# Windowed attention on eight cores: TensorE's program as a loop of four-slot steps, evictions of 1024 columns

**Profiler page.** The page is one execution under the profiler, slowest core; times in us unless marked ns, Lnnn a source line. Parts: engine busy times, 40 slices in busy tenths (PEclk is TensorE's granted clock), DMA queues, the critical chain, the costliest instruction groups (busy, mean ns, idle before and its releaser), DMA issues.

```text
span 541.1 us, 31828 instructions; the slowest of 8 cores (530.2 to 541.1 us)
## 1 busy us (share of the span) xinstructions
PE 462.1 (85%) x14074; PEld 348.7 (64%) x14074; DVE 396.7 (73%) x777; ACT 414.3 (77%) x859; POOL 384.8 (71%) x402
## 2 busy tenths in 40 slices
PE   0006989998889999999999999999899999999875
PEld 0003557766677677777777777676677777777764
DVE  2875697866678787887977887697686797696750
ACT  0106889887869888888888899898698889788643
POOL 0003299866959969878878879778678879777881
PEclk9999999998999999999999999999899999999988
DMA  8992553461534452453454345336144535324500
GB/s 203 328 313 83 163 134 85 112 165 51 144 91 128 143 152 80 130 164 88 126 148 114 107 143 160 97 106 191 51 119 120 149 93 164 87 78 138 151 2 32
DMA packets 44169, 69.42 MB, mean 128 GB/s; under 512 B 6016, under 2 KB 39808, under 8 KB 44032
## 3 DMA queue, kind: packets, MB, share of 16 engines
q1 hardware_dynamic: 42336, 66.08, 42.7%
q10 hardware_dynamic: 1696, 1.31, 0.9%
HBM read 24.90 MB, written 4.72 MB: 55 GB/s over the span
## 4 chain that ended last, share of the span: by engine, by line
PE 76%; DMA 7%; issue 6%; POOL 4%; ACT 4%; DVE 2%; SPq 0%; ACTq 0%; DVEq 0%; POOLq 0%
PE ring L769 17%; PE ring L837 13%; PE ring L854 12%; PE ring L818 12%; PE ring L804 12%; PE ring L758 9%; DMA k_sb<-x_ch 6%; POOL probs L373 2%; POOL e_in L354 2%; DVE stats L596 1%; ACT q_sb L477 1%; DMA v_sb<-v_tok 1%; ACT v_tok L501 1%; ACT e_sb L521 1%; POOL e_half L364 0%
## 5 line engine op out<-in xcount | busy, mean ns | idle before, releaser
L354 POOL TENSOR_TENSOR e_in<-s_pos,row_max 128x512 f32<-128x512 f32 x144 | 148.2, 1043 | 42.0 <-DVE row_max L668 38.9
L373 POOL TENSOR_TENSOR probs<-e_sb,row_inv 128x512 f32<-128x512 f32 x144 | 147.4, 1044 | 2.4 <-DVE row_inv L686 2.4
L769 PE MATMUL ring<-xqk,w_qkv 64*64 64x384 f16 x2304 | 121.6, 329 | 9.4 <-issue 8.3
L544 ACT ACTIVATE o_sb<-ring 128x512 f32<-128x512 f32 x144 | 79.2, 611 | 40.5 <-PE ring L837 39.8
L659 DVE TENSOR_TENSOR s_pos<-ring,pos_up 128x512 f32<-128x512 f32 x144 | 92.7, 684 | 13.9 <-PE ring L804 13.0
L501 ACT ACTIVATE v_tok<-ring 128x512 f32<-128x512 f32 x144 | 78.9, 610 | 28.0 <-PE ring L758 17.6
L521 ACT ACTIVATE e_sb<-e_in 128x512 f32<-128x512 f32 x144 | 92.6, 667 | 7.4 <-POOL e_in L354 7.4
L837 PEld LDWEIGHTS ring<-pt_sb,v_sb 64*64 64x64 f32 x4608 | 76.1, 135 | 31.4 <-issue 30.1
L837 PE MATMUL ring<-pt_sb,v_sb 64*64 64x64 f32 x4608 | 85.9, 221 | 10.8 <-issue 9.3
L644 DVE COPY k_sb<-ring 128x384 f32<-128x384 f32 x144 | 71.3, 551 | 31.7 <-PE ring L769 31.6
L668 DVE TENSOR_REDUCE row_max<-s_pos 128x8 f32<-128x512 f32 x144 | 93.3, 676 | 0.0
(11 more groups left out here) (41 smaller groups left out, 323.9 us busy)
## 6 DMA issues: line engine op xcount, KB each, us to landing
v_sb<-v_tok SPq DMA_DIRECT2D x192, 192.0 KB, 3.4
k_sb<-x_ch SPq DMA_DIRECT2D x18, 512.0 KB, 9.0
xv_in<-x_steps SPq DMA_DIRECT2D x24, 192.0 KB, 3.5
xqk_in<-x_pairs SPq DMA_DIRECT2D x12, 384.0 KB, 5.3
res<-x_out SPq DMA_DIRECT2D x24, 192.0 KB, 3.8
out<-y_sb SPq DMA_DIRECT2D x24, 192.0 KB, 3.7
k_sb<-wkv ACTq DMA_DIRECT2D x2, 256.0 KB, 11.0
k_sb<-wq ACTq DMA_DIRECT2D x2, 128.0 KB, 8.9
```

The lines of the kernel that those rows point to most:

```text
L354: pool.tensor_tensor(e_in[:, w], s_pos[:, w], row_max[:, w, :, None].broadcast_to([P, HEADS, L]), ALU.subtract).then_inc(sub_made, 1)
L373: pool.tensor_tensor(probs[:, par, :, w, :], e_sb[:, par, w], row_inv[:, par, w, :, None].broadcast_to([P, HEADS, L]), ALU.mult).then_inc( ...
L769: last = mm(banks_of(use)[st][w * DH:(w + 1) * DH, 0:PAIR_TOK], w_qkv[r, w_part, col:col + DH], xqk[r, pair % 2, x_part, w * PAIR_TOK:(w + ...
```

**Timings so far.**

| what | value |
|---|---|
| time, median of 3 | 536.02 us (534.95 to 539.13) |
| the profiled execution's own span | 541.1 us, slowest of cores 530.2 to 541.1 |
| PE busy | 462.1 us (85%) |
| ACT busy | 414.3 us (77%) |
| DVE busy | 396.7 us (73%) |
| POOL busy | 384.8 us (71%) |
| chain that ended last | PE 76%, DMA 7%, issue 6%, POOL 4%, ACT 4%, DVE 2% |

**Task.**

```python
x = x + attention(_gn(x))          # x: (4, 192, 192, 64), group norm over 32 groups
# attention, on the image rolled by (-4, -4); windows of L = 64 tokens, 8 heads of 64
x_inp = x.reshape(nw, L, c)
q = x_inp @ Wq
k, v = jnp.split(x_inp @ Wkv, 2, axis=-1)
q = q.reshape(nw, HEADS, L, DH) * SCALE      # k and v likewise, without SCALE
sim = jnp.einsum('bhid,bhjd->bhij', q, k) + pos_emb
attn = jax.nn.softmax(sim, axis=-1)
out = jnp.einsum('bhij,bhjd->bhid', attn, v)
out = out.reshape(nw, L, HEADS * DH) @ Wo + bo
```

**Modification.** A step has four slots, so that there are 18 steps. q and k are projected per step, two slices of 256 columns into one place of 1024 columns; x is loaded once per step (before, three times: for q and k, for v, for the residual), the result is added into that same buffer, and the f16 parts, q and k have one place each in place of two. Evictions, the additions of positions, the maxima, subtractions, exps, sums and multiplications go over both windows in one instruction of 1024 columns (q in two of 512), and the half sums on POOL are gone. A slot's 8 transposes of 128x128 become 16 of 64x128 on row halves. All projections of a step stand together at the end of PE's turn, after its scores; transposes and weighted sums of the step before stand at the turn's start. v goes through 32 small transfers per step in place of 8. PE's turn is a hardware loop whose semaphores are counted down at its end; the other engines stay unrolled. The order of PE in a turn, and the place (0 to 3) of each use:

The core of the diff:

```diff
-TILES = 3
+TILES = 4
...
-        xqk_in = sb("xqk_in", [P, QKBUF, PAIR_SIDE])
-        xv_in = sb("xv_in", [P, VBUF, SIDE])
-        xqk = sb("xqk", [P, 2, 2, PAIR_SIDE], F16)
-        xv = sb("xv", [P, 2, 2, SIDE], F16)
-        q_sb = sb("q_sb", [P, 2, SETS, PAIR_TILES, HEADS, L])
-        k_sb = sb("k_sb", [P, 2, SETS, PAIR_TILES, HEADS, L])
+        x_sb = sb("x_sb", [P, XBUF, TILES, EVEN, UNIT_TOK, WIN, HPAIRS])
+        x_norm = sb("x_norm", [P, 2, SIDE])
+        x_f16 = sb("x_f16", [P, 2, TILES, EVEN, UNIT_TOK, WIN, HPAIRS], F16)
+        q_sb = sb("q_sb", [P, SETS, TILES * EVEN * HPAIRS, SLICES, UNIT_TOK])
+        k_sb = sb("k_sb", [P, SETS, SLICES, TILES, EVEN, HPAIRS, UNIT_TOK])
...
-        ring = [[pb(f"ring{i}_{j}", [P, 512]) for j in range(2)] for i in range(PAIRS)]
+        ring = [pb(f"ring{i}", [P, 2, 512]) for i in range(PAIRS)]
```

More of the change, by code:

```diff
@@ L63 @@
[L63 to L76, removed]
-def ring_uses(steps):
[L81 to L117, removed]
@@ L120, in build, with uses_of_turn @@
-def build(nc, x_ch, x_pairs, x_steps, x_out, wq, wkv, wo, bo, pos, out):
-    STEPS = x_out.shape[0]
-    PAIRS_OF_STEPS = STEPS // 2
+FIRST_OF_HALF = (1, 2)
+LAST_OF_HALF = (0, 3)
+LAST_OF_STEP = 3
+V_READ_BY_EXP = (-1, 1)
+Y_DONE_BY_MAX = 8
+LOW_DONE_BY_SUB = -1
+NORM_AHEAD = 4
+TURN = (
[5 rows of a table added]
+def uses_of_turn(turn, steps):
+    for kind, ahead, n, pair in TURN:
+        if 0 <= turn + ahead < steps:
+            yield (kind, turn + ahead, n), pair
+def ring_uses(steps):
+    number, pair_of, before, taken = {}, {}, {}, []
+    count = [0] * PAIRS
+    for turn in range(-1, steps + 1):
+        taken.append([max(0, c - 1) for c in count])
+        for use, pair in uses_of_turn(turn, steps):
+            number[use] = len(number)
+            pair_of[use] = pair
+            before[use] = count[pair]
+            count[pair] += 1
+    taken.append([max(0, c - 1) for c in count])
+    return number, pair_of, before, taken
@@ L128, in build @@
     STAGES = 6
[L129 to L133, removed]
+    number, pair_of, before, taken = ring_uses(STEPS)
     ctx = ExitStack()
@@ L255, in wait_turned, with wait_filled @@
[L255 to L261, removed]
+            return ring_free[pair_of[use]]
+        def wait_filled(eng, *uses):
+            wait(eng, ring_filled, max(number[use] for use in uses) + 1)
         def is_slot(slot):
             return 0 <= slot < SLOTS
-        def part(step, which):
-            return part_ahead(step, which, STEPS)
@@ L269, in head_rows, with is_step, copy @@
[L269 to L276, removed]
+        def is_step(step):
+            return 0 <= step < STEPS
+        def copy(eng, to, banks):
+            return nc.scalar.activation(to, banks, ACT.Copy) if eng is nc.scalar else nc.vector.tensor_copy(to, banks)
@@ L292, in store_y, with load_x @@
-            def store_y(step):
[L293 to L306, removed]
+            def load_x(step):
+                if not is_step(step):
+                    return
+                wait(sp, y_stored[step % XBUF], 16 * (step // XBUF))
+                sp.dma_start(x_sb[:, step % XBUF].rearrange("p a e t w h -> p (a e t w h)"),
+                             x_steps[step]).then_inc(x_loaded[step % XBUF], 16)
@@ new lines, in turn_v @@
+            def turn_v(step, half):
+                if not is_step(step):
+                    return
+                wait(sp, exp_made, max(1, TILES * step + V_READ_BY_EXP[half]))
+                if step >= 1:
+                    wait_filled(sp, ("o", step - 1, LAST_OF_HALF[half]))
+                for s in range(SLICES):
+                    for e in range(EVEN):
+                        at = e * L + s * UNIT_TOK
+                        sp.dma_start(v_sb[at:at + UNIT_TOK, half].rearrange("p w h a b d -> p (w h) (a b d)"),
+                                     v_tok[e * L:(e + 1) * L, step % 2, s, half].rearrange(
+                                         "p a b d -> p (a b d)")).then_inc(v_ready[half], 16)
@@ L422, in _ @@
+            for turn in range(-1, STEPS + 1):
+                slot = TILES * turn
+                probabilities(slot - 3)
+                below_max(slot - 1)
+                probabilities(slot - 2)
+                probabilities(slot - 1)
+                below_max(slot)
+                below_max(slot + 1)
+                low_part(turn + 1)
+                probabilities(slot)
+                below_max(slot + 2)
         @block.scalar
@@ L480, in read_k @@
-            def read_k(use):
-                if use is None:
-                    return
-                _, pair, s = use
-                if s < SLICES_A_STEP and pair >= 2:
-                    wait_filled(act, ("s", PAIR_TILES * (pair - 1) - 1))
-                wait_filled(act, use)
-                for st in range(SETS):
-                    nc.scalar.activation(head_rows(k_sb, pair, st, s), tokens_of(banks_of(use)[st]),
-                                         ACT.Copy).then_inc(free_of(use), 1)
@@ L492, in read_v @@
-            def read_v(use):
-                if use is None:
-                    return
-                _, step, tile = use
-                if tile == 0:
-                    wait_turned(act, step - 1)
-                wait_filled(act, use)
-                for st in range(SETS):
-                    nc.scalar.activation(v_tok[:, step % 2, :, tile, st, :],
-                                         banks_of(use)[st][:, :].rearrange("p (s d) -> p s d", d=DH), ACT.Copy,
-                                         scale=1.0 / W_UP).then_inc(free_of(use), 1)
@@ L505, in _ @@
-            for tile in range(2):
-                read_v(("v", 0, tile))
-            read_q(("q", 0, 0))
-            read_v(("v", 0, 2))
-            for s in range(1, 4):
-                read_q(("q", 0, s))
-            read_k(("k", 0, 3))
-            for s in range(4, 8):
-                read_q(("q", 0, s))
-            read_k(("k", 0, 7))
-            def exps(slot, w):
+                wait(act, x_normal, step + 1)
+                if step >= 1:
+                    wait_filled(act, ("v", step - 1, 2))
@@ new lines, in high_part, with read_v @@
+                nc.scalar.activation(x_f16[:, 0].rearrange("p a e t w h -> p (a e t w h)"), x_norm[:, step % 2],
+                                     ACT.Copy).then_inc(x_hi_made, 1)
+            def read_v(step, tile):
+                if not is_step(step):
+                    return
+                use = ("v", step, tile)
+                turned = [("o", step - 2, LAST_OF_STEP)] if step >= 2 else []
+                wait_filled(act, use, *turned)
+                half, a = divmod(tile, HALF)
+                nc.scalar.activation(v_tok[:, step % 2, :, half, :, a].rearrange("p s b d -> p b s d"),
+                                     banks_of(use)[:, :, :].rearrange("p b (s d) -> p b s d", d=DH), ACT.Copy,
+                                     scale=1.0 / W_UP).then_inc(free_of(use), 1)
@@ L535, in read_o @@
-            def read_o(slot):
-                if not is_slot(slot):
-                    return
-                step, tile = divmod(slot, TILES)
-                use = ("o", slot)
-                wait_filled(act, use)
-                if tile == 0 and step >= 1:
-                    wait_filled(act, ("out", step - 1))
-                for w in range(WIN):
-                    nc.scalar.activation(o_sb[:, :, w, tile].rearrange("p s h t -> p h s t"),
-                                         banks_of(use)[w][:, :].rearrange("p (h s t) -> p h s t", h=HEADS, s=SLICES),
-                                         ACT.Copy).then_inc(free_of(use), 1)
@@ new lines, in exps @@
+                nc.scalar.activation(e_sb[:, slot % 2], s_pos[:, slot % 2].rearrange("p w h j -> p (w h) j"),
+                                     ACT.Exp, scale=1.0 / SIM_UP).then_inc(exp_made, 1)
+            for turn in range(-1, STEPS + 1):
+                slot = TILES * turn
[20 more added lines that the diff above has]
+                exps(slot + 4)
@@ L612, in _, with normalise @@
             dve.wait_ge(gn_made, 1)
[L614 to L615 removed]
+            def normalise(step, first=1):
+                if not first <= step < STEPS:
                     return
[L617 to L620 removed]
@@ L647, in _ @@
-            for s in (0, 1, 2, 4, 5, 6):
-                read_k(("k", 0, s))
-            def add_positions(slot, w):
+                wait(dve, x_loaded[step % XBUF], 16 * (step // XBUF + 1))
+                if step >= 3:
+                    wait(dve, sub_made, max(1, TILES * (step - 2) + LOW_DONE_BY_SUB))
+                nc.vector.tensor_scalar(x_norm[:, step % 2], x_sb[:, step % XBUF].rearrange("p a e t w h -> p (a e t w h)"),
+                                        gn_tab[:, 0:1], gn_tab[:, 1:2], ALU.subtract, ALU.mult).then_inc(x_normal, 1)
@@ L670, in sums @@
-            def sums(slot, w):
```

(80 more changed lines are left out.)

594 lines of the change are left out of this document (181 added, 413 removed).

**Outcome.** Slower: a run takes 65.1% more time than it did.

The changed kernel takes 888.24 us (median of 4 runs, 884.17 to 888.84) against 536.71 us in the same comparison: 1.651 times the time before, 95% interval 1.642 to 1.659. In the profiled run all eight cores lie between 882.8 and 886.5 us.

The account below looks back on a forecast made before the run. TensorE was taken to bound the kernel: per four slots its terms summed to minus 0.7 us, 12.6 us over 18 steps, and the drain added 5 us. From 536.0 this gave 528.4 us, predicted as 528.5, range 508 to 552.

Parts of the forecast that it names:

- the term for the projections of q and k: PE, per four slots: 192 products of 256 columns take 6.9 us against 6.4 us, plus 0.5 us.
- The way to slower that the prediction named: Bunched projections: PE waits 1.5 us more per step, issue gaps shrink 0.3 us more; 550 us (slower by over 1%: 0.28).
- the other terms: PE, per four slots: transposes minus 0.8 us, instruction issue minus 0.8 us, new waits plus 0.4 us.
- What bounds the kernel: TensorE bounds the kernel before, matmuls end to end; less work on other engines saves nothing directly.
- The 16 transposes of a slot: PE: 16 half-row transposes take 0.83 us a slot against 1.03 for 8; minus 0.8 us per four slots.
- Waits behind the projections: PE reaches the first weighted sum before ACT has copied its transposed operand: plus 0.4 us per four slots.
- The end of the kernel: The drain: four slots of softmax without projections beside it in place of three, plus 5 us.

**Why the prediction was wrong.**

The prediction said 528.5 us, range 508 to 552, and faster; the kernel took 888.2 us.

**The main cause is how TensorE's moving operand lies in SBUF.** With one copy of x for all uses, the change lets the products of q and k walk x_f16 with 16 bytes from element to element, and the output projection walk o_sb with 256 bytes. A product of q or k (64 rows by 256 columns, f16) then takes 114 ns; with nothing changed but that the operand is one run of neighbours it takes 30 ns, and the kernel 648.5 us. With the output read straight as well, its 64 products take 3.6 to 3.9 us a turn in place of 7.5, and the kernel 619.2 us. The same step of 16 bytes put into the kernel before takes that from 539.0 to 821.9 us by itself. The Trainium skill, Advanced Engine Details and Errata, section "SBUF Cachelines", says that SBUF has lines of 16 bytes, that at least two accesses to one line are needed to absorb its latency, and that a new line at each access is penalised. The runs agree: with four elements of each 16 bytes read one after another, over the same memory, a product takes 30 ns, as when straight; with one it takes 114 ns, at a granted clock of 1.00 and of 0.50 alike.

**The step that failed** is the term for the projections of q and k. The prediction scaled their 50 ns for 384 columns down to 33 ns for 256, added "an estimated 3 ns of fixed cost", and so had 6.9 us for the 192 products of a turn. It took the column count from the diff and not the order in which the columns are read. They took 21.9 us: 15.0 us a turn more than said. The output projection had no term, which means unchanged per column, 3.7 us: it took 7.5 us, 3.8 more. The second pair of v's products ran at the half clock behind the slow ones, 2.3 us in place of 1.4. Together 19.7 us a turn, or 355 us in 18, against the 360 us between 528.5 and 888.2. A turn took 44.4 us where the prediction's 25.4 and these 19.7 make 45.1; the other terms gave the 0.7 back, and what is left of the 360 us lies at the kernel's start and end and stays open. The way to slower that the prediction named, waits of 1.5 us more a step behind the bunched projections, was not it: the changed kernel waits 4.6 us for other engines in 400 us.

**What bounds the kernel** was said right: PE did before and does after (busy 801.8 of 886.5 us), and the lighter load of ACT (372.8 us in place of 414.3) and of POOL (293.9 in place of 384.8) did not shorten it.

**A second cost was not seen at all, and the first hid it.** After the projection, v is rearranged by 32 transfers of 64 KB a step that land on 8 partitions each. They ran at 73 to 76 GB/s, which for 2.1 MB is 28 us, more than a turn of 24.6 us. Under strided reads, at 44.4 us a turn, this cost next to nothing: landing them on 16 partitions took the kernel from 888.2 to 883.9 us. With straight reads it cost some 70 us: the same edit took 619.2 to 547.5 us. The prediction had no term for transfers.

**The small terms** are read from the kernel with straight reads and v landed on 16 partitions, on a core with a mean clock of 0.984. The 16 transposes of a slot take 0.64 us (said 0.83, before 1.03 for 8). The 192 products of q and k take 5.8 us straight: they were said to grow from 6.4 to 6.9 us and shrank. Waits behind the projections come to 0.33 + 0.38 + 0.67 = 1.4 us a turn (said 0.4). The turn is 24.6 us (26.1 before, said 25.4). The end of the kernel, from the last start of a product of v, takes 49.5 us (529.1 - 479.6) against 43.1 us before (541.1 - 498.0): 6.4 us more, said 5. So the transposes and the end went the forecast way, the wait was undersized, and the products of q and k went the other way.

That kernel took 547.5 us against 539.5 us before; its cores ended between 525.7 and 545.7 us, as some were granted a clock of 0.81 for over 100 us. The four cores with a clock of 0.976 or more ended between 525.7 and 529.4 us, those of the kernel before between 525.5 and 539.0. Its straight reads also leave out the rearrangement that the reference's tokens need. So whether the change with its layout mended is faster than the kernel before is not settled by these runs.

**What to carry to other kernels.**

Before costing a product by its columns, write down the step in bytes from one element of its moving operand to the next. Here four neighbours out of each 16 bytes, with gaps between the fours, cost no more than one straight run. One element per 16 bytes made f16 products on 64x64 quarters of the array 3.8 times as long (114 against 30 ns), and a step of 256 bytes made f32 ones twice as long (118 against 57 ns). A place to look for the rearrangement instead is an engine that copies the data anyway and has slack; no run here tried that. And when one cost is taken away, look for the transfers that it gave time to: a turn made shorter must still be longer than what its DMA needs.

**What the runs showed of the hardware that was not expected.**

- The products with one element per 16 bytes last as long at half clock as at full clock: 28 of them 615 to 628 ns at a granted clock of 1.00, the 164 behind them 628 ns at 0.50 (one turn of the changed kernel). A fall of the clock beside them is free, and only what follows pays: 2.29 us in place of 1.40 for the second pair of v.
- At the start of the changed kernel the granted clock is recorded as 1.00, and yet the 12 products of v there take 2.74 us in place of the 1.47 us of later turns. The durations of a known group are a check on the recorded clock.
- While PE was busy all the time with the slow products, the granted clock fell to 0.50; with straight reads it stood at 1.00 through the same 192 products (305.70 to 311.50 us). A full busy share did not keep the clock up here.
- Both layouts cost about the same a column and instruction, 0.45 ns for f16 at a step of 16 bytes and 118 / 256 = 0.46 ns for f32 at 256 bytes. As type and step differ together, whether a bigger step costs more by itself isn't shown.
- 64 KB landed on 16 partitions in place of 8 takes about half of the DMA engines' total time (19.6% of 881.6 us in place of 40.5% of 886.5 us for all transfers of SyncE's queue in the kernel with the strided reads), with the same bytes, the same transfers and 8 more small packets for each.
